# Causal attention inside a decoder kernel: the turned blocks of a group come two in every other step

## What was changed

The table of the steps in which the units are turned is another one. Units 0, 2, 4, 6, 8 and the weights (unit 10) stay in their steps; units 1, 3, 5, 7 and 9 are turned in the step of the unit before them, and their copies, which follow the table, stand one step earlier as well.

```diff
-    TURN = (5, 6, 7, 8, 9, 10, 11, 12, 13, 14, 15)
+    TURN = (5, 5, 7, 7, 9, 9, 11, 11, 13, 13, 15)
```

## The program it belongs to

```python
def _L1_attn_ref(x, Wqkv, bqkv, Wo, bo):          # x [4, 512, 512], 16 heads of 32
    kqv = (x @ Wqkv + bqkv).reshape(b, s, 3, NUM_HEADS, HEAD_SIZE)
    q, k, v = kqv[:, :, 0], kqv[:, :, 1], kqv[:, :, 2]
    scores = jnp.einsum("bsnh,btnh->bnst", k, q) / math.sqrt(HEAD_SIZE)
    ones = jnp.ones_like(scores)
    scores = jnp.triu(scores) + -10000.0 * jnp.tril(ones, k=-1)
    attn = jax.nn.softmax(scores, axis=2)
    out = jnp.einsum("bnkq,bknh->bqnh", attn, v)
    return out.reshape(b, s, NUM_HEADS * HEAD_SIZE) @ Wo + bo
```

## The kernel as it stood

| | before |
|---|---|
| time, median of 3 runs | 1982.58 us (1977.41 to 1987.19) |
| the profiled execution: its time / its span | 1980.37 us / 1978.6 us |
| TensorE busy, whole span | 1683.0 us (85%) |
| stretch of the causal stage, 938 to 1380 us | 442.00 us |
| busy in it: TensorE / VectorE / ScalarE | 406.52 / 304.43 / 247.16 us |
| granted TensorE clock in it | 0.97 |

### Its profile

One profiled execution on the slowest core, in us unless ns is written; L12 is line 12 of the kernel. 1 busy time (PEld: TensorE's weight loads), 2 busy tenths in 40 slices (PEclk: granted clock), 3 DMA queues, 4 the chain that ended last, 5 costly groups with the idle time before them and its releaser, 6 DMA issues. The chain is left out here.

```text
span 1978.6 us, 26497 instructions
## 1 busy us (share of the span) xinstructions
PE 1683.0 (85%) x9132; PEld 1167.0 (59%) x9164; DVE 1211.3 (61%) x2307; ACT 849.6 (43%) x1811; POOL 565.6 (29%) x544
## 2 busy tenths in 40 slices
PE   7999949999564999975899898998488598999995
PEld 5787835555333665653666665665276366777774
DVE  5476636667667999973684867766367588212212
ACT  2222117776555566652574655645133233221211
POOL 4043425767221323312222313230123011112111
PEclk9999969999787999997999999998799699999998
DMA  6100036522110000004121211210331300101000
GB/s 191 65 22 1 1 98 191 158 83 68 44 43 0 1 1 1 1 1 133 55 65 54 64 57 52 65 43 23 104 96 62 98 0 1 43 1 43 1 22 22
DMA packets 63261, 102.66 MB, mean 52 GB/s; under 512 B 11404, under 2 KB 22284, under 8 KB 62616
## 3 DMA queue, kind: packets, MB, share of 16 engines
q1 hardware_dynamic: 54680, 86.60, 13.8%
q0 software_dynamic: 6144, 12.60, 2.4%
q10 hardware_dynamic: 2304, 1.77, 0.3%
HBM read 54.78 MB, written 4.19 MB: 30 GB/s over the span
## 5 line engine op out<-in xcount | busy, mean ns | idle before, releaser
L2331 PE MATMUL bank<-fp_xT,fp_wH 128*128 128x512 f32 x704 | 188.5, 410 | 17.2 <-DVE fp_wL L2223 16.7
L1451 ACT ACTIVATE causal_probs<-bank,causal_neg 128x512 f32<-128x512 f32 (+3 forms) x256 | 134.3, 531 | 113.9 <-DVE causal_neg L1542 74.1
L2331 PEld LDWEIGHTS bank<-fp_xT,fp_wH 128*128 128x128 f32 x704 | 132.8, 190 | 54.3 <-issue 22.5
L2277 DVE SCALAR_TENSOR_TENSOR fp_h<-bank,fp_h 128x512 f32<-128x512 f32 x44 | 30.3, 688 | 195.1 <-PE bank L2331 193.8
L2130 POOL TENSOR_TENSOR fp_hT<-fp_h,fp_hT 128x512 fp32r<-128x512 f32 x44 | 57.8, 1313 | 314.2 <-ACT fp_hT L2173 314.2
L2344 PE MATMUL bank<-fp_wd,fp_hT 128*128 128x512 f32 x528 | 136.6, 407 | 0.1
L764 DVE TENSOR_REDUCE heads_neg<-bank 128x1 f32<-128x512 f32 x128 | 87.2, 681 | 74.3 <-PE bank L809 74.2
L735 ACT ACTIVATE heads_probs<-bank,heads_neg 128x512 f32<-128x512 f32 x128 | 88.3, 690 | 103.2 <-DVE heads_neg L764 103.0
L2344 PEld LDWEIGHTS bank<-fp_wd,fp_hT 128*128 128x128 f32 x528 | 99.0, 188 | 25.4 <-issue 0.5
L1145 PE MATMUL bank<-weights_raw,ternary_qT 128*128 128x512 bf16 x433 | 106.3, 392 | 7.5 <-ACT ternary_silu L961 5.8
L1345 POOL DMA_DIRECT2D causal_qS<-causal_qk x96 | 48.1, 508 | 222.1 <-DVE causal_qk L1500 222.1
(11 more groups left out here) (275 smaller groups left out, 3973.0 us busy)
## 6 DMA issues: line engine op xcount, KB each, us to landing
heads_xd<-X SPq DMA_DIRECT2D x64, 128.0 KB, 2.6
heads_cd<-in_ctx SPq DMA_DIRECT2D x64, 128.0 KB, 2.7
causal_qS<-causal_qk SPq DMA_DIRECT2D x96, 64.0 KB, 2.8
causal_qS<-causal_qk POOLq DMA_DIRECT2D x96, 64.0 KB, 2.5
causal_kS<-causal_qk SPq DMA_DIRECT2D x96, 64.0 KB, 2.5
causal_kS<-causal_qk POOLq DMA_DIRECT2D x96, 64.0 KB, 2.4
X<-in_x SPq DMA_DIRECT2D x4, 1024.0 KB, 7.6
heads_cT<-in_ctxT SPq DMA_DIRECT2D x4, 1024.0 KB, 5.6
```

The lines of the kernel that those rows point to most:

```text
L1451: act.activation(probs_of(i)[:, h + one], view[:, one], ACT.Exp, bias=neg[:, G % 2, at:at + 1], accum_out=total[:, G % 2, at:at + 1]).then ...
L2331: last = pe.matmul(bank, w[:, k, i, of], x[:, k], start=n == 0 and k == 0, stop=n == 2 and k == NF - 1)
```

## Measured

Run time went up by 0.88%.

| | before | after |
|---|---|---|
| time, median of 5 runs each | 1981.50 us (1976.87 to 1987.19) | 1998.58 us (1995.52 to 2000.62) |
| ratio after / before | | 1.0088, 95% interval 1.0063 to 1.0112 |
| span of the profiled execution | 1978.6 us | 1996.8 us |

The kernel became slower by 17.1 us (1998.58 - 1981.50). The instructions of the page are the same 26497. The last output tiles of the stage begin at 1375.63 before and at 1395.20 after, 19.57 us later. The stage's first projection that waits for the low part of q begins at 935.61 before and at 934.04 after, and VectorE adds the last output tile to X at 1391.37 and 1410.79, so the stage grew by 21.0 us; the span outside it was 2.8 us shorter. The stage is where the time went.

What follows compares the result with a forecast made beforehand. TensorE, one stream in program order, was taken to set the pace. From 1982.6 us, stalls of 11 x 1.75 + 0.4 = 19.7 us less 5.6 us returned gave net +14 us: 1996 us, range 1983 to 2006.

Steps and rivals of the forecast that it cites:

- The stall of a group, 1.75 us in 11 groups: Step 5: unit 1 waits for VectorE's copy of the previous group's turned weights, 1.6 to 2.0 us, say 1.75, 11 times.
- Three groups are spared, because an output tile in step 4 hides the copy: Groups 5, 9 and 13: a 3.6 us output tile in step 4 hides the weights copy, so no stall was counted.
- The last group has no projection and loses 0.4 us: Last group, without a projection: unit 1's wait for the weights copy loses perhaps 0.4 us.
- ScalarE starts the high part of q sooner, so the 5.6 us in which the projection waits for its low part go: ScalarE keeps unit 7 a step earlier, starts q's high part 0.6 us sooner; the projection's 5.6 us of waits come back.
- The other pairs count as nothing: Units 3, 5, 7 and 9, turned one step earlier: counted as nothing, since both banks are kept in the step between.
- Little of the stall comes back, and it costs what it lasts: Step 5: nothing behind the stall can run ahead and later scores follow TensorE, so little of 19.7 us comes back.
- The rival, 1979.9 us: ScalarE and VectorE run ahead during the stall; 16.8 us of score waits on exponentials go too: 1979.9 us; no separate chance.

## Review

### Why the prediction was right in sign and size, and where some of its steps failed

The main cause. In the change the second unit of a group is turned one step earlier, into the bank from which VectorE still has to copy the turned weights of the group before. TensorE waits for that copy in 15 groups, 20.8 us in all, where it waited for it nowhere before; the kernel went from 1981.50 to 1998.58 us. With that unit alone put back and the other four pairs kept the kernel took 1972.88 us beside 1979.15 for the kernel before on the same chip; with all pairs kept and the copy moved ahead on VectorE it took 1979.08; the copy moved ahead without the pairs gave 1979.12. So the loss hangs on this one wait and on what follows from it, and not on turning two units together.

The sum, term by term:

- *The stall of a group, 1.75 us in 11 groups.* Right, a little high. The waits are 1.49 us in eight groups and 1.91 us in three, 17.7 us, where 19.3 was forecast. It could be read before the change as the end of the copy less the start of what stood behind the first unit, with 0.15 us to wake.
- *Three groups are spared, because an output tile in step 4 hides the copy.* Wrong. They waited 0.78 us each, 2.3 us. The tile delays TensorE, but VectorE adds that same tile to X ahead of the copy and so is delayed with it. Work of one engine hides a copy on another only if the copying engine does not itself wait for that work.
- *The last group has no projection and loses 0.4 us.* It was 0.80 us.
- *ScalarE starts the high part of q sooner, so the 5.6 us in which the projection waits for its low part go.* Wrong in size: it fell to 4.2 us. The longer of these waits, 0.54 and 0.74 us, became 0.37 to 0.41, but no less: the high part (0.69 us) and the low part (0.75 us) that follow one another are longer than the work that TensorE has in between. The forecast took away the delay and forgot the chain under it.
- *The other pairs count as nothing.* Wrong, and in the kernel's favour. Alone, without the early unit 1, they gave 6.3 us (1972.88 against 1979.15, ratio 0.9979, interval 0.9967 to 0.9990). Where the gain comes from is open: the waits on exponentials came to 17.9 us in 19 times with these pairs alone, where they were 16.8 us in 23 times before, and the waits on x fell from 4.2 to 2.7 us. Which pair gives what was not tried.
- *Little of the stall comes back, and it costs what it lasts.* Wrong in its second half; that the total of +17 came near the +14 forecast is in part luck. Unit 1 moved early alone, all else as before, cost 34.2 us (2013.37 against 1979.15), not the 20.6 us of its waits. The clock is most of the difference: behind a wait of 1.90 us the granted clock fell to 0.72 and the values' product took 4.03 us instead of 2.36, and over the stage the time taken away by a lower clock rose by 11.7 us beside 20.7 us more of idle time (an estimate from the traces, good to about 3 us). In the full change these two were 5.0 and 16.9 us. The forecast had no clock in it, counted three stalls as none and the other pairs as nothing, and these errors partly cancel. With unit 1 early the other pairs made the kernel about 15 us faster (2013.37 against 1998.58, from two sets of runs). In the traces 6.7 us of that are clock and 3.8 us idle time; why the clock falls less often with them stays open.
- *The rival, 1979.9 us: while TensorE stalls, ScalarE and VectorE run ahead, and the 16.8 us in which scores wait for exponentials go.* It did not happen; these waits were 15.7 us after.

### What to carry to other kernels

When a buffer has two kinds of users, moving one user earlier in the schedule moves it towards the other's copy, not only towards its own kind: read, for each use, the end of the copy that frees the buffer and the start of the instruction that would come next. An in-order engine then holds back everything behind the waiting instruction. Where only one item of a regular pattern meets such a copy, leave that item or reorder the copy on its engine: here the pattern without that item was a small gain (0.9979), and the whole was a loss (1.0088).

### What the runs showed of the hardware

A wait on TensorE can cost more than it lasts. With unit 1 alone turned early, 15 waits for the copy of the weights, 20.6 us in all, made the kernel 34.2 us slower. In one group TensorE was busy 1.31 us of the 3 us around a wait of 1.90 us, the granted clock then fell to 0.72, and the next product took 4.03 us; with the copy moved ahead the same product behind a wait of 1.25 us ran in 2.36 us.

In the two kernels with unit 1 early and the copy in its old place the granted clock was 0.50 to 0.62 shortly behind all six waits of 1.90 or 1.91 us, and 1.00 behind the 24 waits of 1.49 us or less. The six stand at the same place of a batch, so their length and the work around them are not told apart by this.

Elsewhere the length does not decide it. A wait of 1.62 us before a projection was followed by full clock in the kernel before (eight loads in 1.69 us). A wait of 1.63 us before the same projection was followed by half the clock with unit 1 early (3.06 us). Such a wait of 1.63 us had the same 3.06 us behind it in a kernel without the early unit that was no slower than the one before.
